# Second layer of a two-layer attention kernel: layer norms folded into weights and product scales, stages one iteration apart

## The edit

In routing, the two folded matrices that meet normalised rows are centred as ScalarE takes them from PSUM (each row's mean is subtracted), the score's 1/16 is multiplied in there, and the third fold moves behind the first batch's keys. In the second layer TensorE transposes the rows as they are, and the reciprocal deviations are multiplied where the products leave PSUM. Scores come one iteration after the load, feed-forward four; several buffers get longer rings, and the residual rows are loaded a second time. (Here `b` is a batch, `n` an iteration, `shift(-1)` the batch one before.)

```diff
 # routing, TensorE
+            pe.wait_ge(ones_set, 2)
+            pe.wait_ge(parts_set, KD)
             fold_columns()              # + one more column: the mean part of u
-            pe.wait_ge(fold_read, 2)
-            fold_squares(2)
+            pe.wait_ge(fold_read, 1)
             pe.wait_ge(bc_set, 4)
...
                     tally(4 * i + (2 * c + 5), 1)
+                    if isinstance(i, int) and i == 0 and c == 0:
+                        pe.wait_ge(fold_read, 2)
+                        fold_squares(2)
                     second_values(i, c)
 # routing, ScalarE
+            for k in range(KD):
+                last = nc.scalar.activation(spare[:, k, :], wq_n[:, k, :], ACT.Identity, scale=-D ** -1.5, accum_out=row_sum[:, k:k + 1])
+            last.then_inc(summed, 1)
+            act.wait_ge(summed, 1)
+            for k in range(KD):
+                nc.scalar.mul(mean_part[:, k:k + 1], row_sum[:, k:k + 1], bk[:, k:k + 1]).then_inc(parts_set, 1)
-            for n, dst in enumerate((gt, wa_t)):
+            for n, (dst, scale) in enumerate(((gt, D ** -0.5), (wa_t, 1.0))):
                 act.wait_ge(folded, n + 1)
-                nc.scalar.copy(dst[:, :, :].rearrange("p a b -> p (a b)"), square_ps[n][:, :]).then_inc(fold_read, 1)
+                for m in range(KD):
+                    last = nc.scalar.activation(dst[:, m, :], square_ps[n][:, m * D:(m + 1) * D], ACT.Identity, scale=scale,
+                                                accum_out=fold_sum[:, n, m:m + 1])
+                last.then_inc(summed, 1)
+                act.wait_ge(summed, n + 2)
+                nc.scalar.mul(fold_mean[:, n, :], fold_sum[:, n, :], -1.0 / D).then_inc(meaned, 1)
+                act.wait_ge(meaned, n + 1)
+                for m in range(KD):
+                    last = nc.scalar.activation(dst[:, m, :], dst[:, m, :], ACT.Identity, bias=fold_mean[:, n, m:m + 1])
+                last.then_inc(fold_read, 1)
...
-            act.wait_ge(folded, 4)
-            nc.scalar.copy(ffn_w..., square_ps[2][:, :]).then_inc(fold_read, 1)      # now behind the first batch's keys
 # second layer, loads
+                sp.dma_start(side[b.c % 4]...)                      # ring of 4, was 2
+            def load_residual(b):
+                    sp.wait_ge(x3_done, b.n - 1)
+                sp.dma_start(xr[b.c % 2][:, :, :], x2_view[b.n]).then_inc(xr_in[b.c % 2], 16)
-                b = n.shift(-5)
+                b = n.shift(-3): load_residual;  b = n.shift(-7): store the result
 # second layer, TensorE
             def transposes(which, b):
-                pe.wait_ge(xn_done[which], b.n + 1)
+                if which == 0:
+                    pe.wait_ge(x_in[b.c % 4], 16 * (b.turn(4) + 1))
+                else:
+                    pe.wait_ge(x3_done, b.n + 1)
...
-   scores(-2) attention(-3) feed(-5) mix(-3) transposes0(-1) transposes1(-4)        # order in an iteration, with lags
+   scores(-1) attention(-2) transposes0(0) feed(-4) transposes1(-3) mix(-2)
 # second layer, ScalarE
-   pt_copy(-3) exps(-2) tanh(-5) xt_copy0(-1) xt_copy1(-4) sides(0)
+   sides(0) pt_copy(-2) xt_copy0(0) exps(-1) xt_copy1(-3) tanh(-4)
 # second layer, VectorE
-            def normal(which, b, src):
-                for t in range(TT):
-                    last = V.tensor_scalar(xn[which][:, t, :], src[:, t, :], mv[which][:, t, 0:1], rstd[which][:, t:t + 1],
-                                           ALU.subtract, ALU.mult)
             def add_side(b):
+                dve.wait_ge(rstd_done[0], b.n + 1)
-                V.scalar_tensor_tensor(out=att[b.c % 2][:, :, :], in0=sim_ps..., scalar=SC, in1=sided[b.c % 2][:, :, :], ...)
+                for t in range(TT):
+                    last = V.scalar_tensor_tensor(out=att[b.c % 2][:, t, :], in0=sim_ps[:, t * J:(t + 1) * J],
+                                                  scalar=rstd[0][:, b.c % 4, t:t + 1], in1=sided[b.c % 2][:, t, :], ...)
             def biased(b):
-                V.tensor_tensor(pre[:, :, :], ff_ps..., bias_w..., ALU.add)
+                dve.wait_ge(rstd_done[1], b.n + 1)
+                for t in range(TT):
+                    last = V.scalar_tensor_tensor(out=pre[b.c % 2][:, t, :], in0=ff_ps[:, t * D:(t + 1) * D],
+                                                  scalar=rstd[1][:, b.c % 4, t:t + 1], in1=bias_w[:, :], ...)
-   invert(-3) add_side(-2) normal0(-1) biased(-5) normal1(-4) attended(-3) statistics0(0) statistics1(-3) aggregate0 aggregate1 add_eps0 add_eps1
+   attended(-3) invert(-2) statistics1(-3) add_side(-1) aggregate1(-3) statistics0(0) add_eps1(-3) aggregate0(0) add_eps0(0) biased(-4)
```

More of the change, by code:

```diff
@@ L41 @@
     "small_in x_in0 x_in1 x_in2 x_in3 side_in0 side_in1 pre_set coef_set sided_a sided_b bn0 bn1 mv0 mv1 "
-    "var0 var1 half_set rstd0 rstd1 xn0 xn1 xt_made0 xt_made1 xt_out0 xt_out1 sim_made att_done max_done "
+    "var0 var1 half_set rstd0 rstd1 xr_in0 xr_in1 side_in2 side_in3 xt_made0 xt_made1 xt_out0 xt_out1 sim_made att_done max_done "
     "exped inverted pt_made pt_out pv_made x3_done ff_made pre_done tanh_done res_done stored0 stored1"
@@ L762, in route @@
         s0 = sb("s0", [P, 1])
+        spare = sb("spare", [P, KD, D])
+        row_sum, mean_part = sb("row_sum", [P, KD]), sb("mean_part", [P, KD])
+        fold_sum, fold_mean = sb("fold_sum", [P, 2, KD]), sb("fold_mean", [P, 2, KD])
+        u_mean = sb("u_mean", [P, 1])
         ctxt = [sb(f"ctxt{n}", [P, KD, J]) for n in range(2)]
@@ L783, in route @@
         folded, fold_read, bc_set = sem("folded"), sem("fold_read"), sem("bc_set")
+        summed, meaned, parts_set, u_set = sem("summed"), sem("meaned"), sem("parts_set"), sem("u_set")
         m_made, m_read, v_made, v_read = sem("m_made"), sem("m_read"), sem("v_made"), sem("v_read")
@@ L869, in fold_columns @@
                      + [(column_ps[:, 2 + m:3 + m], [(wk_n[:, k, cols(m)], bq[:, k:k + 1]) for k in range(KD)]) for m in range(KD)]
-                     + [(column_ps[:, 4:5], [(bqb[:, k, :], bk[:, k:k + 1]) for k in range(KD)])])
+                     + [(column_ps[:, 4:5], [(bqb[:, k, :], bk[:, k:k + 1]) for k in range(KD)])]
+                     + [(column_ps[:, 5:6], [(onesf[:, :], mean_part[:, k:k + 1]) for k in range(KD)])])
             def tally(n, c):
@@ L915, in _ @@
             pe.wait_ge(bc_set, 1)
+            pe.wait_ge(ones_set, 2)
+            pe.wait_ge(parts_set, KD)
             fold_columns()
-            pe.wait_ge(fold_read, 2)
-            fold_squares(2)
+            pe.wait_ge(fold_read, 1)
             pe.wait_ge(bc_set, 4)
-            pe.wait_ge(ones_set, 2)
             def four_bits(i):
@@ L972, in _ @@
             nc.scalar.copy(bqb[:, :, :], bq[:, :].unsqueeze(2).to_broadcast([P, KD, P])).then_inc(bc_set, 1)
-            for n, dst in enumerate((gt, wa_t)):
-                act.wait_ge(folded, n + 1)
-                nc.scalar.copy(dst[:, :, :].rearrange("p a b -> p (a b)"), square_ps[n][:, :]).then_inc(fold_read, 1)
+            act.wait_ge(fold_in[0], 32)
+            for k in range(KD):
+                last = nc.scalar.activation(spare[:, k, :], wq_n[:, k, :], ACT.Identity, scale=-D ** -1.5, accum_out=row_sum[:, k:k + 1])
@@ L976, in _ @@
             act.wait_ge(folded, 3)
             nc.scalar.copy(w2b[:, :, :], column_ps[:, 2:4].unsqueeze(2).to_broadcast([P, KD, P])).then_inc(bc_set, 1)
-            nc.scalar.copy(u[:, :], column_ps[:, 0:2]).then_inc(bc_set, 1)
+            nc.scalar.copy(u_mean[:, :], column_ps[:, 5:6]).then_inc(u_set, 1)
+            act.wait_ge(u_set, 1)
+            nc.scalar.activation(u[:, :], column_ps[:, 0:2], ACT.Identity, scale=D ** -0.5, bias=u_mean[:, 0:1]).then_inc(bc_set, 1)
             nc.scalar.mul(s0[:, :], column_ps[:, 4:5], D ** -0.5).then_inc(bc_set, 1)
-            act.wait_ge(folded, 4)
@@ L981, in _, with read_ffn @@
-            nc.scalar.copy(ffn_w[:, :, :].rearrange("p a b -> p (a b)"), square_ps[2][:, :]).then_inc(fold_read, 1)
             act.wait_ge(bc_set, 4)
+            def read_ffn():
+                act.wait_ge(folded, 4)
+                nc.scalar.copy(ffn_w[:, :, :].rearrange("p a b -> p (a b)"), square_ps[2][:, :]).then_inc(fold_read, 1)
             def read(i, c):
@@ L990, in read @@
                                      bias=s0[:, 0:1]).then_inc(m_read, 1)
+                if isinstance(i, int) and i == 0 and c == 0:
+                    read_ffn()
                 act.wait_ge(v_made, 2 * i + (c + 1))
                 nc.scalar.copy(values[:, bass.ds(b, 1), :].rearrange("p a j -> p (a j)"), v_ps[c][0:J, 0:D]).then_inc(v_read, 1)
-            with act.Fori(0, B // 2) as i:
+            for c in range(2):
+                read(0, c)
+            with act.Fori(1, B // 2) as i:
                 for c in range(2):
@@ L1454, in second_layer @@
         x2 = [sb(f"x2{n}", [P, TT, D]) for n in range(4)]
-        side = [sb(f"side{n}", [P, TT, J]) for n in range(2)]
+        xr = [sb(f"xr{n}", [P, TT, D]) for n in range(2)]
```

(124 more changed lines are left out.)

## The computation

```python
def _layernorm(x, axis=-1, eps=1e-05):
    m = jnp.mean(x, axis=axis, keepdims=True); v = jnp.var(x, axis=axis, keepdims=True)
    return (x - m) / jnp.sqrt(v + eps)
# x: (16, 256, 256), ctx: (16, 120, 256), side: (16, 256, 120)
x = x + L0_xattn(layernorm(x), ctx)          # 16 heads of 64
x = x + L0_ffn(layernorm(x))                 # 8 experts, the top 512 tokens of each
# second layer:
q_in = layernorm(x)
Q = q_in @ Wq.T + bq;  K = ctx @ Wk.T + bk;  V = ctx @ Wv.T + bv
att = Q @ K.T / 16 + (beta_risk + beta_prio - beta_impl) * side
x = x + softmax(att) @ V
x = x + tanh(layernorm(x) @ weight @ aux_weight1 @ aux_weight2 + bias)
```

## The kernel as it stood

| | before |
|---|---|
| time, median of 3 runs (lowest to highest) | 936.66 us (935.97 to 936.77) |
| profiled execution: time / span | 937.37 us / 935.6 us |
| mean granted TensorE clock, share of full | 0.938 |
| busy share PE / DVE / ACT / POOL | 89% / 70% / 46% / 45% |
| busy time PE / DVE / ACT / POOL | 835.5 / 654.5 / 432.3 / 421.5 us |
| DMA, mean over the span | 60.08 MB, 64 GB/s |

### Profiler output for the unedited kernel

The page is one execution under the profiler, slowest core; times in us unless marked ns, Lnnn a source line. Parts: engine busy times, 40 slices in busy tenths (PEclk is TensorE's granted clock), DMA queues, the critical chain, the costliest instruction groups (busy, mean ns, idle before and its releaser), DMA issues. The chain is left out here.

```text
span 935.6 us, 19025 instructions
## 1 busy us (share of the span) xinstructions
PE 835.5 (89%) x6487; PEld 720.5 (77%) x6487; DVE 654.5 (70%) x1675; ACT 432.3 (46%) x858; POOL 421.5 (45%) x453
## 2 busy tenths in 40 slices
PE   4899999999999999999998869947899999159985
PEld 4788898988888888988896658737789889147774
DVE  3667767767776777777767536786688786049994
ACT  3464455455454645564454304330455654025552
POOL 0365555455555455555555410042245664425653
PEclk8999999999999999999999779985899999658999
DMA  6101101110110111011001033102355453322331
GB/s 234 51 2 52 41 12 52 52 36 16 50 42 17 41 50 39 11 50 50 22 12 35 23 121 141 37 12 64 107 152 153 129 130 41 52 75 85 123 100 57
DMA packets 46356, 60.08 MB, mean 64 GB/s; under 512 B 9697, under 2 KB 42850, under 8 KB 44642
## 3 DMA queue, kind: packets, MB, share of 16 engines
q1 hardware_dynamic: 40162, 51.03, 16.5%
q0 software_dynamic: 6144, 8.39, 5.3%
HBM read 42.61 MB, written 16.79 MB: 63 GB/s over the span
## 5 line engine op out<-in xcount | busy, mean ns | idle before, releaser
L511 POOL TENSOR_TENSOR a_prob<-a_prob,a_negmax 128x480 f32<-128x480 f32 x128 | 123.5, 986 | 193.1 <-DVE a_negmax L630 193.1
L519 POOL TENSOR_TENSOR a_prob<-a_prob,a_rden 128x480 f32<-128x480 f32 x128 | 124.9, 996 | 2.0 <-DVE a_rden L640 2.0
L544 DVE TENSOR_TENSOR a_otl<-ap_pv,a_oth 128x512 fp32r<-128x512 f32 x64 | 44.2, 691 | 88.6 <-ACT a_oth L459 88.6
L466 ACT ACTIVATE a_prob<-a_prob 128x480 f32<-128x480 f32 x128 | 74.0, 602 | 55.7 <-POOL a_prob L511 55.7
L451 ACT COPY a_pt<-ap_t 120x512 f32<-120x512 f32 x128 | 69.2, 589 | 51.1 <-PE ap_t L370 51.0
L357 PEld LDWEIGHTS ap_sim<-a_kt,a_qt 64*128 64x128 f32 x1024 | 62.1, 187 | 24.1 <-issue 23.8
L267 PE MATMUL ap_job<-a_xnh,a_wqhi 128*128 128x256 f32 x256 | 77.3, 302 | 3.4 <-DVE a_wqlo L544 2.7
L621 DVE TENSOR_TENSOR a_prob<-ap_sim,a_bias 128x480 f32<-128x480 f32 x128 | 77.6, 647 | 3.3 <-PE ap_sim L357 3.3
L370 PE MATMUL ap_t<-ident,a_prob 128*120 128x128 f32 x512 | 72.2, 284 | 7.4 <-POOL a_prob L519 7.4
L630 DVE TENSOR_REDUCE a_negmax<-a_prob 128x4 f32<-128x480 f32 x128 | 76.9, 642 | 0.0
L357 PE MATMUL ap_sim<-a_kt,a_qt 64*128 64x120 f32 x1024 | 73.9, 284 | 0.0
(11 more groups left out here) (244 smaller groups left out, 2158.7 us busy)
## 6 DMA issues: line engine op xcount, KB each, us to landing
expert_raw<-in_we SPq DMA_DIRECT2D x8, 1536.0 KB, 7.2
a_xin<-in_x SPq DMA_DIRECT2D x16, 256.0 KB, 3.0
a_xres<-in_x SPq DMA_DIRECT2D x16, 256.0 KB, 2.7
x<-a_x SPq DMA_DIRECT2D x16, 256.0 KB, 3.0
xn<-a_xn SPq DMA_DIRECT2D x16, 256.0 KB, 2.2
l_x<-x SPq DMA_DIRECT2D x16, 256.0 KB, 2.9
out<-l_res SPq DMA_DIRECT2D x16, 256.0 KB, 2.2
a_ctxt<-in_ctxt SPq DMA_DIRECT2D x16, 120.0 KB, 3.1
```

The source lines that it names most:

```text
L466: nc.scalar.activation(ap, ap, ACT.Exp, scale=DH ** -0.5).then_inc(exped, 1)
L511: nc.gpsimd.tensor_tensor(ap, ap, negmax[g % 2][:, odd, :].unsqueeze(2).to_broadcast([P, TT * 2, J]), ALU.add).then_inc(shifted, 1)
L519: nc.gpsimd.tensor_tensor(ap, ap, rden[g % 2][:, odd, :].unsqueeze(2).to_broadcast([P, TT * 2, J]), ALU.mult).then_inc(normed, 1)
```

## A guess before measuring

The prediction took TensorE as nearly full in the second layer apart from waiting on VectorE's normalisation. Gains of 7, 4 and 2 us against 5.5 us of routing: 936.7 - 13 + 5.5, about 929 us, range 922 to 935.

## On the chip

New time over old: 0.983, so faster.

The changed kernel took 920.6 us, the median of four runs (920.05 to 921.53), against 936.32 us for the kernel before beside it (935.89 to 936.77): a ratio of 0.983, 95% interval 0.9808 to 0.9852.

What follows compares the result with a forecast made beforehand.

Steps and rivals of the forecast that it cites:

- the layer's start: Second layer's start: only the transposed copy left between scaled side and scores, score stage one iteration closer; 4 us won.
- The first term: Second layer's start: first scores no longer wait for statistics, power and normalisation; counted within the 4 us.
- The steady steps: Second layer's iterations: TensorE's wait for normalised rows goes, iteration falls only to about 5 us; 7 of 8.0 us won.
- The drain: End of the second layer: the normalisation of the last batches goes; 2 us won.
- Routing: Routing ahead of the experts: centring and the moved third fold lengthen the threshold search; 5.5 us lost.
- the two causes: Routing: ScalarE's centring delays the fifth tally, 3 us; the third fold between later tallies, 2 to 3 us more.
- The rival: Second layer: VectorE's longer list keeps iterations near 5.5 us, layer gives 4, routing costs 7, 940 us; chance of slower 0.07.

## Looking back

### Why the forecast got the direction right and the size wrong

**The main cause of the gain.** The second layer fell from 119.2 to 97.2 us because two things went together: VectorE lost its normalisations, and the stages were put in another order at nearer lags. Neither is enough for the steady steps, which took 5.54 us before and 4.79 after. With the normalisations folded away but the stages in the old order and at the old lags, the later steps took 5.32 us, the layer 109.8 us and the kernel 933.5 us, against 934.8 for the kernel before beside it. With the new order, but VectorE's four normalising instructions kept as work on which nobody waits, the steps took 6.08 us, the layer 115.0 us and the kernel 937.8 us, against 935.0. The first four steps follow the order: 16.1 us in both kernels with the new one, 22.4 to 24.2 us in the six with the old one, with or without normalisation and wait. Order and lags were changed together, on all engines; which of them counts was not separated.

**The step that failed: the layer's start.** The forecast counted 4 us for the start, from the scores no longer waiting for statistics, power and normalisation, and priced the steps behind the first scores as steady ones. The first term was near: transposing raw rows alone, with nothing else moved, brought the first scores from 11.4 to 6.9 us after the layer's first load. In the profile of the changed kernel it was 8.9 us, because a bias load, behind which the first copy stands, took 6.0 us there. But the start is longer than its first scores: the first four steps fell from 24.2 to 16.1 us, 8.1 us that had no term in the sum. Start and first steps together gave 10.5 us instead of 4. Before the change each product of a batch waited there for a copy by ScalarE, which waited for the product ahead of it (the chain that ended last, one step of 6.55 us):

```profile
839.75 2.06 PE lp_sim L1561 x8
841.81 0.44 PE lp_pt L1570 x2
...
842.27 0.38 ACT l_pt L1638
...
842.70 2.07 PE lp_pv L1578 x4
844.77 1.71 PE lp_xt L1551 x8
846.48 1.56 PE lp_sim L1561 x8
```

The first two and the next two of these four steps, before (each row a stretch, its length, the busy time of TensorE, its weight loads, VectorE, ScalarE and GpSimd, then the granted clock):

```profile
827.76:839.75 11.99, 8.60 (x31) 6.63 (x31) 5.46 (x19) 4.07 (x14) 2.18 (x4) 0.50 0.04 10
839.75:851.96 12.21, 11.62 (x53) 9.78 (x53) 10.27 (x42) 5.54 (x16) 4.54 (x7) 0.68 0.20 63
```

and after:

```profile
829.92:838.36 8.44, 7.76 (x31) 7.00 (x31) 4.64 (x20) 3.91 (x14) 3.59 (x6) 0.50 0.49 141
838.36:846.07 7.71, 7.67 (x53) 7.02 (x52) 6.98 (x31) 4.17 (x14) 2.22 (x4) 1.00 0.42 125
```

After the change the raw transposes stand between other products, so that the copies pass under them. In the first two steps the same 31 products, at the half granted clock in both kernels, took 3.5 us less, mainly because TensorE stood still for 0.7 us instead of 3.4. In the next two the same number of products took 4.5 us less; TensorE's busy time fell by 3.95 us, with the granted clock at 1.00 instead of 0.68. So close to half of the 8.1 us is overlap at one clock, and most of the rest came with a clock that rose 17 us after the layer's first load instead of about 30. The page "TensorE: Matmul & The Clock Gate" of the Trainium skill (section "What's actually happening") says that how busy the engine was recently sets the level, 1.2 or 2.4 GHz; the trace agrees, with 0.50 in the first two steps after the change and 1.00 behind them, after a second step in which TensorE was busy for 4.84 of 4.85 us. Warming was not enough by itself: with 32 products that nobody reads ahead of the layer in the old kernel the clock was full for the first scores and back at half within two steps, and the time did not change (ratio 0.9995, 0.9979 to 1.001).

**The steady steps: size nearly right, reason half right.** The forecast took 7 of the 8.0 us for which TensorE waited on normalised rows, with TensorE nearly full behind it; eleven steps gave 8.2 us. But VectorE was fuller still: 15.99 of 16.10 us busy in three steps before the change, so that removing the wait could not be enough. With the wait taken away and the work kept, in the old order, the steps took 5.65 us (the kernel 928.0 us, against 934.8 before, by its start and drain); with the work gone too, 5.32. The forecast credited the removal alone, where the order was needed as well, so that the near hit of this term is in part luck. VectorE's work fell by 0.7 us a step, not by the 1.1 that the forecast had.

**The drain**, where the normalisation of the last batches goes, gave 3.3 us instead of 2. **Routing:** the forecast added 5.5 us. The two profiles differ by 7.2; the changed routing in front of the old layer made the kernel 7.3 us slower (ratio 1.0068, 1.0045 to 1.009), with 5.4 us of it in routing by its profile. The sum was about right, and the two causes were the ones named, but not their shares: centring made the fifth tally of the threshold search 1.5 us late instead of 3, and the third fold widened the gap ahead of the seventh by 4.3 us instead of 2 to 3. A third piece had no term: while ScalarE centres, TensorE stands still, and the granted clock fell to 0.50 in the stretch from 566 to 569 us (1.00 before the change), and the products between the fifth and the sixth tally took 2.04 and 1.06 us instead of 1.13 and 0.61, which set the sixth back by another 1.3 us. In the profile of the changed kernel the product of the third fold took 3.61 us, in part at the half granted clock; in the four other profiles with this routing it took 2.2 to 2.7 us.

**The rival** of the forecast, a step that stays near 5.5 us because of VectorE's longer list, did not occur: VectorE's list became shorter in time, 13.89 us for three steps instead of 15.99.

Summed from the two profiles: start and first steps -10.5, later steps -8.2, drain -3.3, routing +7.2, stages that the change does not touch -2.6: -17.4 us of span. The medians differ by 15.7; the untouched stages vary by more than that rest from one execution to the next.

### What to carry to other kernels

When two engines are both nearly full in a steady step, a wait of one for the other does not say what its removal is worth. Here the step stayed above 5.3 us when the wait alone went, when wait and work went in the old order, and when the order changed and the work stayed; only work and order together brought 4.79 us. So the order of each engine's list has to be read again after every removal: with the work gone, the chain of the old order showed a ring of about the old length, through stages that stood ahead of the copy that the next scores needed. Cost the first steps of a stage by themselves, at the clock that the trace grants there, and not at the steady step's price.

### What the runs showed of the hardware

VectorE's addition of epsilon, 128 x 2 elements, took 153 ns on average in the kernel with the fold in the old order and 630 ns when ScalarE's tanh was moved, where it met GpSimd's last addition. The groups of VectorE instructions are, first with tanh moved, over 20 us, and then with tanh in its old place, over three steps:

```profile
L1758 DVE TENSOR_SCALAR l_var<-l_mv 128x2 f32<-128x2 f32 x8 | 4.7, 630 | 0.0
```

```profile
L1758 DVE TENSOR_SCALAR l_var<-l_mv 128x2 f32<-128x2 f32 x6 | 0.9, 153 | 0.0
```

With tanh moved, the pair of additions of the step at 864 us ended with GpSimd's 128 x 512 addition, at 865.93 and 865.84 us. In all eleven steps from 848 us on the pair took 1.07 to 1.29 us and ended within some 0.1 us of that addition; with tanh in its old place, where the two did not meet, it took 0.29 us. The page "GPSIMD Engine Reference" of the Trainium skill (section "Key points") says that GpSimd shares its SBUF interfaces with VectorE and contends with some of its instructions; these rows agree, at about 1 us an iteration. VectorE's other instructions in that stretch kept their length (statistics 411 and 412 ns).
